# A vision tower on one core: the pixel normalisation moves from VectorE to ScalarE

### Which function is being tuned?

```python
# per image: 36 patches of 16 x 16 x 3 = 768 pixels, 64 images
x = layernorm(x, ln1_g, ln1_b)          # (x - mu) * rsqrt(var + EPS) * gamma + beta, over the 768 pixels
x = jnp.einsum('bhwp,pd->bhwd', x, W) + bias
x = layernorm(x, ln2_g, ln2_b)          # then position embedding and class token: 37 rows of 256
...
h = h + attention(_layernorm(h))        # rms norm, 16 heads of 64
h = h + mixture(_layernorm(h))          # 16 experts, two chosen for each row, and a shared one
```

### What does the change do?

The normalisation `(x - mean) * rstd` on VectorE becomes `rstd * x + bias` on ScalarE, an activation with a scale and a bias for each row. GpSimd computes the bias, `-mean * rstd`, with two more small operations before it signals `x_rstd`. On ScalarE the two calls stand behind projection steps 4 and 5, and ahead of the first pixel eviction for group 0.

```diff
-        xrs = sb("xrs", [P, 2, 2])
+        xrs = sb("xrs", [P, 2, 4])
...
@@ scalar
+            def pixel_norm(g, t):
+
+                act.wait_ge(x_rstd, g + 1)
+                nc.scalar.activation(xin[0:PR, t, :], xin[0:PR, t, :], ACT.Identity, bias=xrs[0:PR, t, 3:4],
+                                     scale=xrs[0:PR, t, 1:2]).then_inc(xhat_done, 1)
...
                 for s in range(3, 6):
                     project_hi(g, s)
...
+                    if s >= 4 and not last:
+                        pixel_norm(g + 1, s - 4)
...
+            for t in range(2):
+                pixel_norm(0, t)
             pixels_hi(0, 0, 0)
@@ vector
-            def pixel_norm(g, t):
-                dve.wait_ge(x_rstd, g + 1)
-                V.tensor_scalar(xin[0:PR, t, :], xin[0:PR, t, :], xmv[0:PR, t, 0:1], xrs[0:PR, t, 1:2],
-                                ALU.subtract, ALU.mult).then_inc(xhat_done, 1)
...
                 project_lo(g, 4)
-                if not last:
-                    pixel_norm(g + 1, 0)
                 project_lo(g, 5)
-                if not last:
-                    pixel_norm(g + 1, 1)
...
-            for t in range(2):
-                pixel_norm(0, t)
@@ gpsimd, pixel_rstd
                 Q.tensor_tensor(xrs[0:PR, :, 0], xmv[0:PR, :, 1], pw(PR, 3), ALU.add).then_inc(px, 1)
-                pool.wait_ge(px, g + 1)
-                Q.tensor_tensor(xrs[0:PR, :, 1], xrs[0:PR, :, 0], pw(PR, 0), ALU.pow).then_inc(x_rstd, 1)
+                pool.wait_ge(px, 3 * g + 1)
+                Q.tensor_tensor(xrs[0:PR, :, 1], xrs[0:PR, :, 0], pw(PR, 0), ALU.pow).then_inc(px, 1)
+                pool.wait_ge(px, 3 * g + 2)
+                Q.tensor_tensor(xrs[0:PR, :, 2], xmv[0:PR, :, 0], xrs[0:PR, :, 1], ALU.mult).then_inc(px, 1)
+                pool.wait_ge(px, 3 * g + 3)
+                Q.tensor_tensor(xrs[0:PR, :, 3], xrs[0:PR, :, 2], pw(PR, 2), ALU.mult).then_inc(x_rstd, 1)
```

### What does the profiler show before the change?

The page is one execution under the profiler, slowest core; times in us unless marked ns, Lnnn a source line. Parts: engine busy times, 40 slices in busy tenths (PEclk is TensorE's granted clock), DMA queues, the critical chain, the costliest instruction groups (busy, mean ns, idle before and its releaser), DMA issues.

```text
span 915.9 us, 20023 instructions
## 1 busy us (share of the span) xinstructions
PE 685.3 (75%) x6566; PEld 574.9 (63%) x6567; DVE 598.3 (65%) x1537; ACT 379.6 (41%) x1276; POOL 358.5 (39%) x514
## 2 busy tenths in 40 slices
PE   2358989899898989989898999999523888880000
PEld 1347778788787878878877888887422666660000
DVE  2666578777687786768778776856896555561222
ACT  1334537365473645637364564646001444340000
POOL 0112235253432634354263432312103655527885
PEclk9778899999999999999999999999755898895555
DMA  6220010111101011100111100000021443432333
GB/s 178 92 87 30 28 38 12 34 39 34 39 0 58 16 34 39 34 33 6 34 39 34 39 1 12 1 12 2 10 93 37 118 127 108 117 98 73 95 93 83
DMA packets 41520, 47.09 MB, mean 51 GB/s; under 512 B 9798, under 2 KB 35429, under 8 KB 41361
## 3 DMA queue, kind: packets, MB, share of 16 engines
q1 hardware_dynamic: 9494, 17.85, 6.1%
q0 software_dynamic: 10336, 12.17, 5.9%
q10 hardware_dynamic: 21659, 16.66, 5.8%
HBM read 34.58 MB, written 12.00 MB: 51 GB/s over the span
## 4 chain that ended last, share of the span: by engine, by line
PE 31%; issue 28%; POOL 19%; DVE 15%; DMA 3%; ACT 2%; POOLq 1%; SPq 1%; DVEq 0%; ACTq 0%
POOL qk L1698 5%; POOL arena L1557 5%; PE proj L448 5%; DVE xin L1060 4%; PE proj L450 4%; PE proj L449 4%; PE back L448 2%; PE back L449 2%; PE back L450 2%; PE front L531 2%; PE score L724 2%; PE front L448 1%; PE ptps L506 1%; DMA bs2row<-in_L_ffn_bs_dram 1%; PE front L449 1%
## 5 line engine op out<-in xcount | busy, mean ns | idle before, releaser
L821 ACT ACTIVATE arena<-score,negmax 111x111 f32<-111x111 f32 x352 | 119.6, 359 | 48.5 <-DVE negmax L1031 47.7
L1557 POOL TENSOR_TENSOR arena<-arena,rinv 111x444 f32<-111x444 f32 x88 | 81.6, 927 | 147.4 <-DVE rinv L1036 147.3
L448 PE MATMUL proj<-xnt,wqkv 128*128 128x222 f16 x352 | 96.1, 273 | 2.5 <-DVE xnt L1111 1.4
L450 PE MATMUL proj<-xnt,wqkv 128*128 128x222 f16 x352 | 95.7, 272 | 0.0
L449 PE MATMUL proj<-xnt,wqkv 128*128 128x222 f16 x352 | 95.5, 271 | 0.0
L810 ACT ACTIVATE qk<-proj 128x444 f16<-128x444 f32 x88 | 47.6, 541 | 81.5 <-PE proj L450 81.5
L821 ACT ACTIVATION_READ_ACCUMULATOR arena<-score,negmax 111x1 f32 x352 | 74.3, 211 | 0.0
L1021 DVE SCALAR_TENSOR_TENSOR qk<-proj,qk 128x444 f16<-128x444 f32 x88 | 53.9, 613 | 31.2 <-ACT qk L810 30.7
L828 ACT ACTIVATE arena<-ptps 111x444 f16<-111x444 f32 x88 | 48.2, 548 | 49.7 <-PE ptps L506 49.7
L1040 DVE SCALAR_TENSOR_TENSOR arena<-ptps,arena 111x444 f16<-111x444 f32 x88 | 54.4, 618 | 21.5 <-ACT arena L828 21.1
L1031 DVE TENSOR_REDUCE negmax<-score 111x4 f32<-111x444 f32 x88 | 53.3, 606 | 21.9 <-PE score L450 21.8
(11 more groups left out here) (257 smaller groups left out, 2430.7 us busy)
## 6 DMA issues: line engine op xcount, KB each, us to landing
xin<-in_x_dram SPq DMA_DIRECT2D x22, 324.0 KB
y_rows<-qk ACTq DMA_DIRECT2D x54, 128.0 KB, 2.5
pair<-in_L_ffn_We_dram ACTq DMA_DIRECT2D x24, 256.0 KB, 3.2
hrows<-in_L_attn_w_qkv_dram SPq DMA_DIRECT2D x4, 768.0 KB, 7.3
xf_rows<-xf ACTq DMA_DIRECT2D x11, 222.0 KB
out_dram<-hrows SPq DMA_DIRECT2D x30, 72.0 KB
wqkv<-in_L_ffn_be_dram SPq DMA_DIRECT2D x1, 2048.0 KB, 7.1
hrows<-in_L_attn_w_out_dram SPq DMA_DIRECT2D x2, 512.0 KB, 3.5
```

The source lines that it names most:

```text
L448: pe.matmul(dst, lh[0], rh[0], start=first, stop=False, **kw)
L450: return pe.matmul(dst, lh[1], rh[0], start=False, stop=last, **kw)
L821: ins = nc.scalar.activation(probs[0:R, u % 3, j, :], score_ps[u % 2][0:R, j * R:(j + 1) * R], ACT.Exp, bias=negmax[0:R, u, j:j + 1], accu ...
L1557: Q.tensor_tensor(probs[0:R, u % 3], probs[0:R, u % 3], rinv[0:R, u, :].unsqueeze(2).to_broadcast([R, HU, R]), ALU.mult).then_inc(probs_re ...
```

### How long did it take before?

| | |
|---|---|
| median of 3 runs | 920.59 us (916.66 to 924.15) |
| span of the profiled execution | 915.9 us |
| TensorE (PE) busy | 685.3 us, 75% |
| VectorE (DVE) busy | 598.3 us, 65% |
| ScalarE (ACT) busy | 379.6 us, 41% |
| GpSimd (POOL) busy | 358.5 us, 39% |
| mean granted TensorE clock | 0.875 |

### What did the forecast say?

VectorE's normalisation was taken to hold up TensorE in eight groups. 8 x (3.18 + 1.7 - 0.7) = 33 us off, with 2 us lost elsewhere, gave 920.6 - 33 + 2 = 889 us, range 878 to 905 us.

### Did it help?

The edit saved 3.2% of the run time.

The changed kernel takes 888.55 us, median of 5 runs (887.94 to 896.13), against 919.42 us for the kernel before (5 runs, 916.66 to 924.15). The ratio is 0.968, 95% interval 0.964 to 0.972: 31 us off. The profiled execution is the one of 896.13 us; its first passes ran at a lower granted clock than those of the profile before (0.55 against 0.78 from 90 to 110 us), so the two profiles are compared pass by pass and not by their spans.

The account below looks back on a forecast made before the run.

Parts of the forecast that it names:

- The stall, 3.18 us in each of eight passes: In the projection half of eight groups with expert scaling, TensorE waits 3.18 us for the first normalised tile; expected to go.
- 1.7 us a pass for the low clock behind the stall: After TensorE's wait, granted clock 0.62 over 3.60 us and 0.92 over 4.00 us: 1.7 us of matmul time lost.
- ScalarE's normalisation, about 0.8 us: Estimated from ScalarE's SBUF copies for 768 elements; tile normalised at about 337.1 us, before TensorE ran dry at 337.22 us.
- 0.7 us of new waiting in each of the eight passes: On ScalarE, the second normalisation stands ahead of its eviction of the first transposes, adding 0.7 us of waiting per group.
- 2 us lost in the passes without scaling, and at the start: Groups without expert scaling, and the start, may lose 0.7 us each, 2 us together.
- The way to slower: Scaling holds ScalarE's SBUF read, stall stays, added work costs 14 us: about 935 us; slower by over 1%, chance 0.05.

### Why was the prediction right?

The prediction was 889 us, and the kernel took 888.55. The main cause is what it named: in each of the eight passes in which GpSimd also scales expert weights, VectorE's normalisation of the first pixel tile was drawn out from 0.67 to 4.58 us while GpSimd ran that 4.09 us scaling of 1536 elements, and TensorE had to wait 3.18 us for it. On ScalarE the normalisation takes 1.02 us beside the scaling, and TensorE's wait for it fell to 0.17 us. That the overlap is the cause was shown with the kernel before in which GpSimd only started its scaling once both tiles were normalised: with the normalisation still on VectorE, it took 0.67 us in every pass, and the kernel took 879.11 us against 915.33. VectorE's load was as before in it, so its lighter load in the changed kernel, 0.67 us twice a pass, is not needed to explain the gain.

- *The stall, 3.18 us in each of eight passes:* right. In seven passes that could be compared whole, TensorE's idle time fell by 17.7 us, 2.5 us a pass: 3.18 less the new waits.
- *1.7 us a pass for the low clock behind the stall:* the mechanism was right, the size a little high. TensorE's busy time fell by 9.6 us in seven passes, 1.4 us each; and in the eighth pass the clock had not fallen after the stall, so nothing came back there. The granted clock was as low in each of the seven (0.79 over 8 us, of which the missing share is again 1.7 us), but the busy time came down by less than that. The Trainium skill's page TensorE: Matmul & The Clock Gate, section "What's actually happening", has two levels, 1.2 and 2.4 GHz, by how busy the array has been. The profile agrees: granted 0.62 and 0.92 in the 3.6 and 4.0 us that follow a wait of 3.18 us, mixtures of the two levels (cut finer, it is 0.50, the lower one, from 341.6 to 342.2 us), and 1.00 where the waits were 0.17 and 0.49 us.
- *ScalarE's normalisation, about 0.8 us, begun 0.56 us later than VectorE's for GpSimd's two more operations, so that the tile is just in time for TensorE:* the delay was right, 0.55 us from GpSimd's first operation (1.55 us to the normalisation in place of 1.00); the duration was mis-sized. It took 1.02 us, so the tile was not in time but 0.17 us late. The estimate came from copies with a constant scale; this one takes a bias and a scale for each row, and no run separates the two. The Trainium skill's page ScalarE: Activation LUTs, section "What ACT_TABLE_LOAD costs", gives 280 ns + 0.833 ns for each element with a bias for each row, and some 93 ns for one more operand of that kind; an estimate by that page is 280 + 640 + 93 = 1013 ns, and the trace agrees with 1022.
- *0.7 us of new waiting in each of the eight passes, by the second normalisation standing ahead of the eviction of the first transposes:* right, 0.17 + 0.49 = 0.66 us in the pass looked at.
- *2 us lost in the passes without scaling, and at the start:* right in size, from one execution each. In the pass ahead of the first scaling TensorE's two waits for the pixels rose from 2.62 and 1.80 us to 3.38 and 2.43 us, and in the pass behind the last scaling a wait of 0.65 us is new: 2.0 us together. The first of these waits was anywhere from 2.58 to 3.16 us in the other kernels that normalise on VectorE, so part of its rise can be chance. At the start nothing was lost to the pixels: TensorE's first transposes waited for constants. From the eighth scaling to the end of the passes TensorE's idle time fell by 1.8 us, which fits: 3.18 us of stall, less 0.66 and 0.65 us of new waits.
- *The way to slower, that GpSimd holds ScalarE's read too:* it did not come. ScalarE's 22 normalisations took 1011 to 1027 ns, beside the scaling or not.

That the sum came within half a microsecond is in part luck. With its terms as measured (27.3 us off in seven passes, 2.5 us in the eighth, 2.0 us lost in the others) it gives 920.6 - 27.8 = 893 us. The 4 us between that and the measured time stand in no term: the median before came down to 919.42 us with two more runs, the stretch behind the passes was 1.5 us shorter in the profile after (274.2 against 275.7 us) for a reason that was not looked for, and the runs of the kernel before alone spread over 7 us.

### What carries over to other kernels?

When an instruction takes several times its usual duration in some passes, look at what ran beside it before counting its work: here a 0.67 us VectorE instruction, drawn out to 4.58 us, ended just behind a 4.09 us GpSimd one. Moving it to ScalarE cures that, but keeping the two apart in time by one wait on GpSimd (879.11 us), or cutting GpSimd's instruction into halves (879.65 us), both against 915.33 us for the kernel before on that chip, did at least as well and put nothing new into ScalarE's program. Count a stall of TensorE with what its clock loses behind it: here 1.4 us a pass on top of 3.18.

### What did the runs show of the hardware?

- VectorE's normalisation was recorded as starting 0.08 us before GpSimd's scaling and was held by it all the same, so the earlier recorded start does not decide.
- Written with two tensors from SBUF, the VectorE instruction was held too: 1.01 us alone, 4.11 us beside the scaling. VectorE's evictions from PSUM were not held: in the changed kernel one took 0.62 and one 0.50 us while the scaling ran, as elsewhere (0.57 to 0.62 us for the first kind, 0.49 to 0.50 for the second, over the whole program).
- The length of the hold has a step. Beside a GpSimd instruction of 512, 768 or 1024 elements VectorE's normalisation took 1.3 to 1.5 us, about twice its own time, and ended before that instruction did (1.32 us within the 2.14 us of 768 elements); beside 1536 elements it took 4.58 us. The Trainium skill's page SBUF - State Buffer, section "SBUF: two separate sides", says that the pair of ports which VectorE and GpSimd share is locked for a whole instruction, for the VectorE instructions that use it, and that the other engine's instruction blocks fully. The 1536 elements agree with that; the smaller sizes do not, and the measurement decides. What makes the step was not tried, and no run tells a short hold from a shared path at a lower rate.
